# A patchwise spectral layer with its steps in a new order, on one core

**Profiler page.** The page is one execution under the profiler, slowest core; times in us unless marked ns, Lnnn a source line. Parts: engine busy times, 40 slices in busy tenths (PEclk is TensorE's granted clock), DMA queues, the critical chain, the costliest instruction groups (busy, mean ns, idle before and its releaser), DMA issues.

```text
span 28631.2 us, 398486 instructions
## 1 busy us (share of the span) xinstructions
PE 25972.5 (91%) x108858; PEld 15841.0 (55%) x108858; DVE 24261.6 (85%) x45752; ACT 19333.8 (68%) x32088; POOL 1432.6 (5%) x1028
## 2 busy tenths in 40 slices
PE   6699996999969999699996999969999699996999
PEld 2466644666446664466644666446664466644666
DVE  6699986999869998699986999869998699986998
ACT  4577765777657776577765777557775577766776
POOL 0100001000010001100011000110001100011000
PEclk9899998999989999899998999989999899998999
DMA  2222212222122221322113221132211321113221
GB/s 49 68 47 46 47 31 71 47 45 47 27 71 47 45 47 27 75 46 48 43 26 77 45 47 43 27 75 46 47 43 27 80 47 45 39 26 80 47 45 40
DMA packets 1186123, 1378.47 MB, mean 48 GB/s; under 512 B 52266, under 2 KB 1118870, under 8 KB 1118998
## 3 DMA queue, kind: packets, MB, share of 16 engines
q1 hardware_dynamic: 1185687, 1373.67, 20.8%
HBM read 1102.53 MB, written 270.86 MB: 48 GB/s over the span
## 4 chain that ended last, share of the span: by engine, by line
issue 84%; PE 8%; DMA 3%; POOL 2%; ACT 2%; SPq 1%; ACTq 0%; DVE 0%; POOLq 0%; DVEq 0%
DMA x_scratch<-arena 2%; PE psum L660 2%; POOL arena L959 2%; PE psum L681 1%; PE psum L632 1%; ACT arena L840 1%; PE psum L610 1%; PE psum L707 1%; PE psum L661 1%; PE psum L633 1%; SPq L407 0%; PE psum L665 0%; ACT arena L807 0%; ACT arena L906 0%; SPq L414 0%
## 5 line engine op out<-in xcount | busy, mean ns | idle before, releaser
L660 PE MATMUL psum<-WA,arena 128*128 128x304 f32 x24576 | 7091.5, 425 | 269.4 <-ACT arena L840 238.3
L660 PEld LDWEIGHTS psum<-WA,arena 128*128 128x128 f32 x24576 | 4595.3, 190 | 2190.2 <-issue 670.6
L889 ACT ACTIVATE arena<-arena 128x304 f32<-128x304 f32 x3072 | 1403.3, 457 | 2897.3 <-DVE arena L1321 2897.3
L840 ACT ACTIVATE arena<-arena,cols 64x2048 f32<-64x2048 f32 (+1 forms) x768 | 3196.6, 4164 | 134.8 <-DMA arena<-x_scratch 128.1
L1147 DVE SCALAR_TENSOR_TENSOR arena<-arena,tap_w 128x512 f32<-128x512 f32 x4096 | 3094.7, 756 | 145.4
L850 ACT ACTIVATE arena<-psum 128x304 f32<-128x304 f32 x4096 | 1529.7, 425 | 2030.2 <-PE psum L665 2024.1
L661 PE MATMUL psum<-WB,arena 128*128 128x304 f32 x8192 | 2770.7, 420 | 0.0
L1239 DVE SCALAR_TENSOR_TENSOR arena<-arena 80x1216 f32<-80x1216 f32 (+1 forms) x2048 | 2164.9, 1096 | 246.6 <-ACT arena L857 245.6
L681 PE MATMUL psum<-arena,FR 128*80 128x304 f32 x6144 | 2136.6, 430 | 186.6 <-ACT arena L850 166.3
L1286 DVE TENSOR_TENSOR arena<-psum,param 80x304 f32<-80x304 f32 x2048 | 961.8, 471 | 1542.9 <-PE psum L681 1499.5
L681 PE MATMUL psum<-arena,FI 128*80 128x304 f32 x6144 | 2153.3, 432 | 114.6 <-ACT arena L906 108.7
(11 more groups left out here) (163 smaller groups left out, 43396.0 us busy)
## 6 DMA issues: line engine op xcount, KB each, us to landing
arena<-x_scratch SPq DMA_DIRECT2D x1024, 512.0 KB, 7.4
arena<-in_x SPq DMA_DIRECT2D x800, 512.0 KB, 6.2
x_scratch<-arena SPq DMA_DIRECT2D x256, 512.0 KB, 6.8
arena<-x_scratch SPq DMA_DIRECT2D x512, 256.0 KB, 3.9
out<-arena SPq DMA_DIRECT2D x512, 256.0 KB, 3.3
arena<-band_scratch SPq DMA_DIRECT2D x8, 1344.0 KB, 5.7
band_scratch<-arena SPq DMA_DIRECT2D x1, 1344.0 KB, 4.8
x_scratch<-padrow SPq DMA_DIRECT2D x16, 64.0 KB, 2.0
```

Of the source, the lines that this page charges most:

```text
L660: mm(o, pixels(q, slice(0, 128), 0, dx), WA[:, dx, :], start=(dx == 0), stop=False)
L840: i = fn(ynorm[p0:p1, k, a, w0:w0 + W, :].rearrange("p w r -> p r w"), xraw[p0:p1, a], ACT.Identity, bias=shift[p0:p1], scale=cols[p0:p1, ...
```

**Timings so far.**

| | before |
|---|---|
| median of three runs | 28,628.43 us |
| profiled execution: its time, its span | 28,632.99 us, 28,631.2 us |
| TensorE (PE) busy over the span | 25,972.5 us (91%) |
| VectorE (DVE) | 24,261.6 us (85%) |
| ScalarE (ACT) | 19,333.8 us (68%) |
| GpSimd (POOL) | 1,432.6 us (5%) |
| granted TensorE clock, mean | 0.959 |
| 200 us of layer 1 (12,800 to 13,000): PE, DVE, ACT busy | 197.78, 182.66, 147.44 us; clock 1.00 |
| 25 us of the residual pass (11,725 to 11,750): PE, DVE, ACT, POOL busy | 0.00, 8.08, 7.64, 7.84 us; clock 0.50, DMA share 0.77, 197 GB/s |

**Reference program.**

```python
# layer 1, P = 8, E = 76 channels for each of q, k, v, v_value
hidden = einsum('bchw,oc->bohw', gn(x), w_hidden)          # 64 -> 304 channels
hdw = depthwise_3x3(hidden, w_dw)
q, k, v, v_value = split(hdw, 4)
qf, kf = rfft2(patch(q)), rfft2(patch(k))
vf = replace_denormals(rfft2(patch(v)) * fft_param)
qk = replace_denormals(qf * kf)
qkp = angle(replace_denormals(qf)) - angle(replace_denormals(kf))
out1 = irfft2(abs(vf) * exp(1j * qkp))
out2 = irfft2(abs(qk) * exp(1j * angle(vf)))
out3 = irfft2(abs(qk) * exp(1j * qkp))
out_i = layernorm(unpatch(out_i), ln_i_w, ln_i_b)           # over the 76 channels
x = x + einsum('bchw,oc->bohw', concat([v_value * out1, v_value * out2, v_value * out3]), w_proj)
```

**Patch.** On TensorE the ninth taps of all four blocks of a step come together after their other taps, and the inverse DFT moves from the step's start to between the transposes and the DFT; the banks are dealt out anew. The lags shrink by one step. VectorE begins its step with the spectra. The product of |q|2 and |k|2 is taken before the logarithms, so that ScalarE takes logarithms of two planes and not of three. ScalarE's row normalisation writes contiguously and reads with a stride. In the residual pass the input chunks from the fifth on are loaded into the part of `img` that is free by then. The first patch rows of layer 1 are loaded before the last chunks of x1 are stored, with the row above the image written by VectorE. The first two input chunks of the next image are loaded before the last output rows are stored, and the next image does not wait for these stores.

```diff
@@ -306,25 +307,26 @@
...
-        conv_bank = (0, 1, 4, 0)
-        dft_bank = (4, 3, 2, 4, 3, 2)
-        cat_bank = (2, 3, 1)
+
+        conv_bank = (0, 1, 2, 3)
+        dft_bank = (2, 3, 0, 1, 2, 3)
+        cat_bank = (4, 0, 1)
         proj_bank = 4
@@ -401,52 +402,52 @@
...
-                def load_again(j, k):
+
+
+                def chunk_at(j, q, ring):
+                    half = slice(64 * q, 64 * q + 64)
+                    return pairs(xring[half, (j + 1) % 4, :]) if ring else img[half, bass.ds(j * 8 - 32, 8), :]
...
                 sp.wait_ge(sac_done, b + 1)
                 for j in range(3):
-                    load_again(j, j + 1)
+                    load_again(j, j + 1, ring=True)
                 for par in range(2):
                     sp.wait_ge(out2_done[par], b * (UNITS // 2) + UNITS // 2)
-                load_again(3, 0)
-                with sp.Fori(0, N_CHUNKS // 4 - 1) as i:
+                load_again(3, 0, ring=True)
+                for j in range(4):
+                    added(j)
+                    load_again(4 + j, (j + 1) % 4)
+                    store_x1(j, (j + 1) % 4, ring=True)
+                with sp.Fori(1, N_CHUNKS // 4 - 1) as i:
                     for j in range(4):
-                        k = (j + 1) % 4
-                        store_x1(i * 4 + j, k)
-
-                        sp.wait_ge(st3_done, b * UNITS + i * 16 + (4 * j + 4))
-                        sp.wait_ge(x1_stored[k], b * 128 + i * 32 + 32)
-                        load_again(i * 4 + (j + 4), k)
-                for j in range(4):
-                    store_x1(N_CHUNKS - 4 + j, (j + 1) % 4)
-                sp.wait_ge(pad_done, b + 1)
-
-                for k in range(4):
-                    sp.wait_ge(x1_stored[k], b * 128 + 128)
-                for r in (H + 1, 0):
-                    sp.dma_start(x1d[bass.ds(b, 1), :, r:r + 1, :].rearrange("o c r w -> (o c) (r w)"),
-                                 padrow[:, :]).then_inc(pad_stored, 16)
-                sp.wait_ge(pad_stored, b * 32 + 32)
-                sp.wait_ge(ln_ready, b + 1)
+                        added(i * 4 + j)
+                        load_again(i * 4 + (j + 4), (j + 1) % 4)
+                        store_x1(i * 4 + j, (j + 1) % 4)
@@ -472,9 +473,22 @@
...
+
+                for k in range(4):
+                    sp.wait_ge(x1_stored[k], b * 128 + 96)
                 load_rows(0)
+                for j in range(4):
+                    added(N_CHUNKS - 4 + j)
+                    store_x1(N_CHUNKS - 4 + j, (j + 1) % 4)
                 for k in range(2):
                     load_residual(k, k)
+                for k in range(4):
+                    sp.wait_ge(x1_stored[k], b * 128 + 128)
+                sp.wait_ge(pad_done, b + 1)
+                sp.dma_start(x1d[bass.ds(b, 1), :, H + 1:H + 2, :].rearrange("o c r w -> (o c) (r w)"),
+                             padrow[:, :]).then_inc(pad_stored, 16)
+                sp.wait_ge(pad_stored, b * 16 + 16)
+                sp.wait_ge(ln_ready, b + 1)
                 load_next(following, 0)
@@ -488,12 +502,16 @@
...
+                sp.wait_ge(yp_done, b * PROWS + PROWS)
+                for k in range(2):
+                    load_x(following, k, k)
                 for k in range(2):
                     store_rows(PROWS - 2 + k, k)
+                sp.sem_inc(image_done, 1)
                 for k in range(2):
                     sp.wait_ge(st_sems[k], b * 512 + 512)
-
-                sp.sem_inc(image_done, 1)
+                sp.sem_inc(image_stored, 1)
 
 
         @block.tensor
@@ -632,37 +650,30 @@
...
-                def conv(n, t, row, pair):
+                def conv(n, t, row):
 
                     k = (t // SBROW) % 2
...
 
-                    for h in range(2):
-                        q = 2 * pair + h
+                    for q in range(BLK):
                         o = psum[:, conv_bank[q], 0:E4]
 
-                        if q < 2 and t >= 1:
-                            pe.wait_ge(hdw_done, b * 4 * NSB + 4 * n - 2 * q)
-                        if q == 1 and t >= 5:
-                            pe.wait_ge(ft_done, b * EMPTIED + tout(n - 1, t - 1, 2) + 1)
-                        if q == 2 and 1 <= t:
-                            pe.wait_ge(ft_done, b * EMPTIED + out_(n - 1, t - 1, 3) + 1)
-                        if q == 2 and t >= 5:
-                            pe.wait_ge(res_done, b * NSB + n - 4)
-                        if q == 3:
-                            pe.wait_ge(hdw_done, b * 4 * NSB + 4 * n + 1)
+                        if t >= 1 and q < 2:
+                            pe.wait_ge(ft_done, b * EMPTIED + out_(n - 1, t - 1, 2 + q) + 1)
+                        if t >= 1 and q >= 2:
+                            pe.wait_ge(vft_done, b * 2 * NSB + 2 * n - 3 + q)
                         for dx in range(3):
                             mm(o, pixels(q, slice(0, 128), 0, dx), WA[:, dx, :], start=(dx == 0), stop=False)
                         mm(o, pixels(q, slice(0, 128), 1, 0), WB[:, 0, :], start=False, stop=False)
 
-                    for h in range(2):
-                        rows = slice(64 * h, 64 * h + 64)
-                        mm(psum[:, conv_bank[2 * pair + h], 0:E4], pixels(2 * pair + h, rows, 1, 2 - h), WB[rows, 1, :],
+                    for q in range(BLK):
+                        rows = slice(64 * (q % 2), 64 * (q % 2) + 64)
+                        mm(psum[:, conv_bank[q], 0:E4], pixels(q, rows, 1, 2 - q % 2), WB[rows, 1, :],
                            start=False, stop=True).then_inc(conv_done, 1)
 
                 def dft(n, t):
@@ -670,14 +681,10 @@
...
-                        if k == 0:
-                            pe.wait_ge(hdw_done, b * 4 * NSB + 4 * n + 3)
-                        if k in (1, 2) and t >= 4:
-                            pe.wait_ge(ft_done, b * EMPTIED + tout(n, t, 2 - k) + 1)
-                        if k in (1, 2) and 1 <= t < 4:
-                            pe.wait_ge(vft_done, b * 2 * NSB + 2 * n - 2 + k)
-                        if k >= 3:
-                            pe.wait_ge(ft_done, b * EMPTIED + out_(n, t, k - 3) + 1)
+                        if k in (2, 3) and t >= 3:
+                            pe.wait_ge(ft_done, b * EMPTIED + tout(n, t, k - 1) + 1)
+                        if k >= 4:
+                            pe.wait_ge(ft_done, b * EMPTIED + out_(n, t, k - 4) + 1)
@@ -686,12 +693,18 @@
...
-                    pe.wait_ge(vft_done, b * 2 * NSB + (2 * m if s < NSB else 2 * NSB))
-                    if t >= 1 and s >= NSB:
-                        pe.wait_ge(ft_done, b * EMPTIED + tout(m, s, 0))
-                    if s < NSB:
-                        pe.wait_ge(hdw_done, b * 4 * NSB + 4 * m + 2)
                     for k, rows in enumerate(rows3):
+
+                        if k == 0 and t >= 1:
+                            pe.wait_ge(res_done, b * NSB + n)
+                        if k >= 1 and s < NSB:
+                            pe.wait_ge(hdw_done, b * 4 * NSB + 4 * m + k)
+                        if k >= 1 and s == NSB:
+                            pe.wait_ge(ft_done, b * EMPTIED + out_(m - 1, s - 1, 3) + 1)
+                        if k >= 1 and s > NSB:
+                            pe.wait_ge(ft_done, b * EMPTIED + tout(m - 1, s - 1, k) + 1)
+                        if k == 2:
+                            pe.sem_inc(third_free, 1)
@@ -699,9 +712,7 @@
...
                 def project(n, t, m, s):
 
-                    pe.wait_ge(ft_done, b * EMPTIED + (out_(m, s, 3) if s < NSB else tout(m, s, 2)) + 1)
-                    if s >= NSB:
-                        pe.wait_ge(res_done, b * NSB + n)
+                    pe.wait_ge(ft_done, b * EMPTIED + tout(m, s, 2) + 1)
@@ -710,19 +721,18 @@
...
                 def layer1(m, s, g):
                     row = m // SBROW if isinstance(m, int) else g * 2 + (s % LBODY) // SBROW
-                    if 3 <= s < NSB + 3:
-                        idft(m - 3, s - 3)
                     if s < NSB:
-                        conv(m, s, row, 0)
-                        conv(m, s, row, 1)
-                    if s >= 4:
-                        transpose_cat(m - 4, s - 4, m, s)
+                        conv(m, s, row)
+                    if s >= 3:
+                        transpose_cat(m - 3, s - 3, m, s)
+                    if 2 <= s < NSB + 2:
+                        idft(m - 2, s - 2)
                     if s < NSB:
                         dft(m, s)
-                    if s >= 4:
-                        project(m - 4, s - 4, m, s)
-
-                bodies(pe, layer1, NSB, 4, LBODY)
+                    if s >= 3:
+                        project(m - 3, s - 3, m, s)
+
+                bodies(pe, layer1, NSB, 3, LBODY)
 
@@ -837,7 +847,7 @@
...
                     p0, p1, a, w0 = ((0, 128, 0, 1), (0, 64, 1, 1), (64, 128, 1, 0))[part]
```

(164 more changed lines are left out.)

7 lines of the change are left out of this document (3 added, 4 removed).

**After the run.** Faster: a run takes 5.1% less time than it did.

The time after the change is 27,166.64 us (27,158.21 to 27,172.47, four runs), against 28,628.47 us before (the median of four runs); the ratio is 0.9489, with a 95% interval of 0.9472 to 0.9505. The kernel is 1,462 us faster, 183 us an image.

What follows compares the result with a forecast made beforehand. TensorE was taken to bound the second layer: 0.75 us times 1,024 steps, 770 us, plus 385 us from residual pass and image ends, made 1,155 of 28,628 us; forecast 27,470 us, range 26,950 to 28,150.

Steps and rivals of the forecast that it cites:

- TensorE's path sets the time: Second layer: TensorE bounds it, 197.8 of 200 us busy; VectorE's 18.0 us a step become about 17.4, below about 19.0.
- the size of the waits: Idle weight loads before the DFT and projection, 1.07 us a step: about half hidden by running matmuls, so 0.5 us gained.
- what removes these waits: New banks, and inverse DFT between transposes and DFT, give ScalarE's copies over 3 us of cover in each step.
- the visit: Ninth taps on TensorE: one visit of about 1.2 us in place of two at 0.72, saving 0.25 us a step.
- the residual pass: Before the second layer: loads into free image space cut a chunk from 10.2 to about 8 us, 28 us an image.
- the ends of an image: Early first rows, early input loads and one step less of drain together save 20 us an image.
- The feared way: ScalarE squares deviations before copying spectra; if VectorE is late, TensorE waits over 1.2 us more a step, time near 28,700 us.

**Why the prediction was right, and where it was not.**

The forecast was 27,470 us in a range of 26,950 to 28,150, faster with a chance of 0.92; the kernel came out at 27,166.64 us, down from 28,628.47 us. The direction and the range held; the gain was 1,462 us where 1,155 us had been summed. For layer 1 that sum had 770 us, and the steps of layer 1 gave 1,028.

**The main cause.** TensorE bounds layer 1 (it has a matmul in flight in all of the 1,000 us from 12,400 to 13,400 after the change), and the stretch from an image's first convolution matmul to its last step's ninth taps fell from 2,523.7 to 2,395.1 us on average over the eight images, 1,028 us in all. In the middle of an image that is a step of 18.86 us in place of 19.81. Two edits carry nearly all of it.

- *The place of ScalarE's row normalisation.* Before, these 4.16 us stood between the second and third copy out of the convolution banks in three of four steps, and the DFT matmuls waited for the copies behind it. The kernel before with only this one call moved ahead of the deviation squares took 28,066.07 us, 570 us less than 28,636.29 us on the same chip, with the step flat at 19.30 us, the very time that one step in four had taken before. Put back between the copies in the kernel after, it cost 1,619 us, more than the whole change had gained.
- *One visit to the ninth taps in place of two.* The kernel after with two visits took 27,561.64 us, 395 us more, and its step was 19.25 us instead of 18.86.

**Right: that TensorE's path sets the time.** VectorE stayed below the step, as forecast, though with less room: it was put at 17.4 us a step and was busy for 17.7 of 18.86.

**Right by luck: the size of the waits.** The forecast put 0.5 us a step on waits before the DFT and the projection, and the place of the normalisation was worth 19.81 - 19.30 = 0.51 us. But the 0.5 was half of two rows of the table of waits, "about half" being a guess, and these rows lost less than that. The projection's weight load waited 23.0 us in 1,000 us before and 23.9 after (50 and 53 steps), so nothing of it went. Of the DFT's 30.3 us, 10.1 went when the normalisation was moved. The rest came from a row that was not counted: the DFT's weight load had a second wait, for the copies out of the convolution banks, beside the one that was. It is the first line here, of the kernel before. The second line is of the kernel before with the one call moved, where the wait for those copies is gone:

```profile
PEld psum L681 <- ACT arena L850: 16.3, 37, 0.8
```

```profile
PEld psum L681 <- ACT arena L906: 20.2, 52, 0.4
```

Together the DFT's two waits fell from 46.6 to 20.2 us in 1,000 us, about 0.5 us a step.

**Wrong: what removes these waits.** The forecast credited "the new banks, and the inverse DFT put between transposes and DFT", which was to give ScalarE's copies over 3 us of cover. That step of the argument failed. With the normalisation early and two visits, the old order of the inverse DFT and the old banks gives 19.30 us a step, and layer 1's new order 19.25: the rest of the new order is worth 0.05 us, about 50 us in all. And with the normalisation between the copies, the new order did not cover it: three of four steps took 20.8 to 21.2 us. What the new banks do is to give four blocks a bank each, which one visit needs. The table of waits names only the copy that came last, not what had held the copy up. The timeline of ScalarE shows it: a 4.18 us normalisation between the copies. A second sign was in the trace as well: the steps took 19.3 us once in four and 19.8 to 20.3 us otherwise, and a mean of 19.8 hid it.

**Mis-sized: the visit.** It was put at 0.25 us, two visits of 0.72 us against one of 1.2, each from its start to the next full matmul, and cost 0.39. The traces give 0.19 us for that difference (two of 0.71 against one of 1.23). The rest lies outside the stretch that was counted: the group ahead of a visit takes 0.60 us to the visit and otherwise 0.51, and the six full matmul records behind it take 1.64 us and otherwise 1.54. The page "TensorEngine Tiling (Array Packing)" of the Trainium skill, section "Key Properties", says that changing the tiling mode drains TensorE; the idle weight loads of 0.41 us on both sides of the 64-row matmuls agree with it.

**Mis-sized: the residual pass.** The forecast was 8 us a chunk and 28 us an image, on the reasoning that the queue at a share of 0.77 had only a quarter left. The trace gives 6.9 us a chunk from the seventh on, where it had been 10.4, and 44.6 us an image (43.4 on the mean of all): without the turn-around of store, wait, load in one slot, the queue moved 317 GB/s where it had moved 209, at a share that the profile counts as 1.09. Some 11 of the 44.6 us come from the fifth and sixth chunks, which are loaded so early that VectorE hardly waits for them (they start 3.6 and 4.1 us after the chunk before, in place of 7.8 and 10.9). The cause was right. That this pass and the early loads together bring about 378 us is shown by a run, the kernel with layer 1's order alone at 27,544.74 us against 27,166.64 us; how these divide is read from the traces, not isolated.

**Partly wrong: the ends of an image.** The forecast was 20 us an image; the traces give 14.3 for one image and 11.7 on the mean of all. The early first patch rows bring nothing: from the last residual add to the first convolution matmul it is 35.0 us before and 35.3 us after. ScalarE's wait there, 15.55 us for the rows before, is 16.40 us for VectorE after, as these rows of the kernel after show (timeline):

```profile
11249.56 0.28 DVE L1235 COPY arena<-cols 64x256 f32<-64x256 f32 x1 [16.15 <-DMA x_scratch<-arena]
...
11250.41 11.38 ACT L850 ACTIVATE arena<-arena,cols 128x2048 f32<-128x2048 f32 x3 [16.40 <-DVE arena L1242]
```

VectorE writes the row above the image, and releases layer 1, only when the last stores of x1 have landed, and those now queue behind the row loads: the last store lands 22.9 us after the last residual add, where it landed 8.3 us after it before. The early input loads (7.5 us an image less) and the drain of layer 1 (the time from the last ninth taps to the last output add, 4.3 us less on average) do gain.

**The feared way did not come.** The rival was that ScalarE, squaring the deviations before it copies the spectra, would hold up the last two DFT matmuls by over 1.2 us a step. In the kernel after, the idle time there is 0.34 us of weight load, and the matmul (0.51 us after its predecessor, as in the rest of the DFT) loses nothing. It is real where ScalarE is late for another reason: with the normalisation between the copies, these matmuls wait 1.23 us.

**The books.** The place of the normalisation 570 us, the visits 395 us, the residual pass and early loads 378 us make 1,343 of 1,462 us. Most of the remaining 119 us is in the traces: the rest of the new order takes 7.3 us an image from the steps (2,452.2 us an image with the normalisation early, 2,444.9 with the new order and two visits; the banks, the inverse DFT's place, the lags and the logarithms of two planes are all in it), 58 us in all, and the shorter drain 34 us; no run isolates these two. Of the 570 us, 0.51 us times 1,024 steps explain 522; most of the other 48 us is the ninth step distance of each image, which takes 24.8 to 25.3 us before and 19.3 to 19.8 with the normalisation early. The parts don't simply add in another order, as the 1,619 us of the misplaced normalisation show.

**What to carry to other kernels.**

When an engine of the bounding chain waits for a copy, look at what the copying engine did just before it: a long operation that no one waits for yet, placed in the middle of a series of copies, holds the bounding engine up. Here one of 4.2 us cost it 0.5 to 1.0 us in each step that had it, and 1.9 to 2.3 us in another order of the same step; moving that one call was worth more than any other edit that was tried alone. Read the times of single steps, not their mean; a cycle in them names the operation that runs in only some of them. A DMA queue that looks three quarters busy may not be near its limit: here one whose loads waited for stores moved half as much again once they no longer did.

**What the runs showed of the hardware.**

- A group of 64-row matmuls between 128-row matmuls costs TensorE more than its own records: one such group less in each step saved 0.39 us of a step, though the same matmuls ran in both kernels. Idle weight load of 0.41 us shows on both sides of a group, the two records ahead of it took 0.09 us longer (0.60 against 0.51), and the six full records behind it 0.10 us longer (1.64 against 1.54).
- The core's DMA queue, with loads of 512 KB issued ahead of stores of 512 KB, moved 317 GB/s over 50 us of the residual pass, against 209 GB/s when each load waited for a store.
- ScalarE's 2,048-column normalisation took 4,164 ns on average with contiguous reads and strided writes and 4,002 ns with strided reads and contiguous writes. The same form took 4,106 to 4,164 ns in the kernels with the first access pattern and 3,969 to 4,002 ns in those with the second, so the side on which the stride lies matters by 3 to 4% at most. Either way it is about 2.0 ns a column, where a square of 1,216 contiguous columns takes 1.22 us, 1.0 ns a column; that the stride is the reason was not isolated.
